# A DLRM top layer summed ahead in single matmuls, its blocks added by VectorE instead of GpSimd

### What does this kernel compute?

```python
e = jnp.stack([tbl_0[ids[:, 0]], ..., tbl_39[ids[:, 39]]], axis=1)      # 512 x 40 x 32
iidx, jidx = jnp.triu_indices(40, k=1)
z = jnp.einsum('bpd,pde,bpe->bp', e[:, iidx, :], bilinear_matrices, e[:, jidx, :])
h = jnp.concatenate([z, dense_ctx], axis=1)                             # 512 x 796
h = jnp.maximum(h @ W_top1 + b_top1, 0.0)                               # 512 hidden
h = jnp.maximum(h @ W_top2 + b_top2, 0.0)                               # 256 hidden
y = h @ W_top3
```

### What does the change do?

The six chunks are taken one by one: six rounds of four single matmuls, each behind every second group, where before a block took two matmuls. There are 24 matmuls as before, but 24 blocks instead of 12. ScalarE copies the four blocks of the first round, with the bias, as before. Every block of the other five rounds is added by VectorE to the part in SBUF, read straight from PSUM. GpSimd adds nothing. (`POOL_FROM = 50` lies behind the last group, so the GpSimd product in the diff is never used.)

```diff
-ROUNDS = [[0, 1], [2, 3], [4, 5]]
+
+ROUNDS = [[0], [1], [2], [3], [4], [5]]
+POOL_ROUNDS = []
+
+POOL_FROM = 50
...
-    look 3 9, inner 0 0, inner 0 1, dense 0, cross 2 0, cross 2 1, view 1 0..1, cross 4 0, view 1 2..3, cross 4 1
-    view 1 4..5, cross 3 0, cross 3 1, cross 4 2, cross 4 3, turn 5, inner 1 0, view 2 0..1, inner 1 1
-    view 2 2..3, cross 5 0, ahead 0 0 0, ahead 0 0 1, view 2 4..5, cross 5 1, cross 5 2, ahead 0 1 0, ahead 0 1 1
-    inner 2 0, inner 2 1, ahead 0 2 0, ahead 0 2 1, turn 6, cross 5 3, cross 6 0, ahead 0 3 0, ahead 0 3 1
-    cross 6 1, cross 6 2, cross 6 3, cross 6 4, turn 7, cross 6 5, view 3 0, cross 7 0, view 3 1, cross 7 1
-    view 3 2, cross 7 2, view 3 3, cross 7 3, view 3 4, cross 7 4, ahead 1 0 2, ahead 1 0 3, view 3 5, cross 7 5
-    inner 3 0, ahead 1 1 2, ahead 1 1 3, turn 8, inner 3 1, cross 8 0, ahead 1 2 2, ahead 1 2 3, cross 8 1
-    cross 8 2, ahead 1 3 2, ahead 1 3 3, cross 8 3, cross 8 4, cross 8 5, cross 8 6, turn 9, cross 8 7, view 4 0
-    cross 9 0, view 4 1, cross 9 1, view 4 2, cross 9 2, view 4 3, cross 9 3, view 4 4, cross 9 4, ahead 2 0 4
-    ahead 2 0 5, view 4 5, cross 9 5, inner 4 0, ahead 2 1 4, ahead 2 1 5, inner 4 1, ahead 2 2 4, ahead 2 2 5
-    cross 9 6, ahead 2 3 4, ahead 2 3 5, cross 9 7
+    look 3 9, inner 0 0, inner 0 1, dense 0, cross 2 0, cross 2 1, view 1 0..1, cross 4 0, ahead 0 0 0
+    view 1 2..3, cross 4 1, view 1 4..5, cross 3 0, ahead 0 1 0, cross 3 1, cross 4 2, ahead 0 2 0, cross 4 3
+    turn 5, inner 1 0, ahead 0 3 0, view 2 0..1, inner 1 1, view 2 2..3, cross 5 0, ahead 1 0 1, view 2 4..5
+    cross 5 1, cross 5 2, ahead 1 1 1, inner 2 0, inner 2 1, ahead 1 2 1, turn 6, cross 5 3, cross 6 0
+    ahead 1 3 1, cross 6 1, cross 6 2, ahead 2 0 2, cross 6 3, cross 6 4, ahead 2 1 2, turn 7, cross 6 5, view 3 0
+    cross 7 0, ahead 2 2 2, view 3 1, cross 7 1, view 3 2, cross 7 2, ahead 2 3 2, view 3 3, cross 7 3, view 3 4
+    cross 7 4, ahead 3 0 3, view 3 5, cross 7 5, inner 3 0, ahead 3 1 3, turn 8, inner 3 1, cross 8 0, ahead 3 2 3
+    cross 8 1, cross 8 2, ahead 3 3 3, cross 8 3, cross 8 4, ahead 4 0 4, cross 8 5, cross 8 6, ahead 4 1 4
+    turn 9, cross 8 7, view 4 0, cross 9 0, ahead 4 2 4, view 4 1, cross 9 1, view 4 2, cross 9 2, ahead 4 3 4
+    view 4 3, cross 9 3, view 4 4, cross 9 4, ahead 5 0 5, view 4 5, cross 9 5, inner 4 0, ahead 5 1 5, inner 4 1
+    ahead 5 2 5, cross 9 6, ahead 5 3 5, cross 9 7
...
+COPIED_ROUNDS = [0] + POOL_ROUNDS
+ADDED_ROUNDS = [r for r in range(len(ROUNDS)) if r not in COPIED_ROUNDS]
+
+
+def blocks_before(rounds, *what):
 
     old = [before_in_bank(*w) for w in what]
-    return max([ahead_number(*w[1:]) + 1 for w in old if w and w[0] == "ahead"], default=0)
+    return max([block_number(*w[1:]) + 1 for w in old if w and w[0] == "ahead" and w[1] in rounds], default=0)
+
+
+def block_number(r, n):
+
+    return NB1 * (COPIED_ROUNDS if r in COPIED_ROUNDS else ADDED_ROUNDS).index(r) + n
...
-            for r in range(1, len(ROUNDS)):
-                for n in range(NB1):
-                    pool.wait_ge(ahead_copied, ahead_number(r, n) + 1)
-                    if r > 1:
-                        pool.wait_ge(merged, NB1 * (r - 2) + n + 1)
-                    nc.gpsimd.tensor_tensor(h1_part[:, 0, n, :], h1_part[:, 0, n, :], h1_part[:, r, n, :],
-                                            ALU.add).then_inc(merged, 1)
...
+            def merge(r, n):
+
+                pool.wait_ge(ahead_copied, block_number(r, n) + 1)
+                if r > POOL_ROUNDS[0]:
+                    pool.wait_ge(merged, NB1 * (POOL_ROUNDS.index(r) - 1) + n + 1)
+                nc.gpsimd.tensor_tensor(h1_part[:, 0, n, :], h1_part[:, 0, n, :], h1_part[:, r, n, :],
+                                        ALU.add).then_inc(merged, 1)
+
...
-                elif what == "ahead" and at[2] == ROUNDS[at[0]][-1]:
+                elif what == "ahead" and at[0] in COPIED_ROUNDS and at[2] == ROUNDS[at[0]][-1]:
                     copy_ahead(at[0], at[1])
...
-                act.wait_ge(merged, NB1 * (len(ROUNDS) - 2) + n + 1)
+                if ADDED_ROUNDS:
+                    act.wait_ge(ahead_added, block_number(ADDED_ROUNDS[-1], n) + 1)
+                else:
+                    act.wait_ge(merged, block_number(POOL_ROUNDS[-1], n) - NB1 + 1)
                 act.wait_ge(h1_opened, n + 1)
                 nc.scalar.copy(h1_ps[n], h1_part[:, 0, n, :]).then_inc(h1_laid, 1)
             copy_z(ZC - 1)
...
+            def add_ahead(r, n):
+
+                dve.wait_ge(ahead_ready, ahead_number(r, n) + 1)
+                if r == ADDED_ROUNDS[0]:
+                    if POOL_ROUNDS:
+                        dve.wait_ge(merged, block_number(POOL_ROUNDS[-1], n) - NB1 + 1)
+                    else:
+                        dve.wait_ge(ahead_copied, n + 1)
+                else:
+                    dve.wait_ge(ahead_added, block_number(r, n) - NB1 + 1)
+                nc.vector.tensor_tensor(h1_part[:, 0, n, :], y_ps[:, bank("ahead", r, n), :], h1_part[:, 0, n, :],
+                                        ALU.add).then_inc(ahead_added, 1)
...
+                elif what == "ahead" and at[0] in ADDED_ROUNDS and at[2] == ROUNDS[at[0]][-1]:
+                    add_ahead(at[0], at[1])
...
-                    if blocks_before(("ahead", r, n)):
-                        pe.wait_ge(ahead_copied, blocks_before(("ahead", r, n)))
+                    if blocks_before(COPIED_ROUNDS, ("ahead", r, n)):
+                        pe.wait_ge(ahead_copied, blocks_before(COPIED_ROUNDS, ("ahead", r, n)))
+                    if blocks_before(ADDED_ROUNDS, ("ahead", r, n)):
+                        pe.wait_ge(ahead_added, blocks_before(ADDED_ROUNDS, ("ahead", r, n)))
```

More of the change, by code:

```diff
@@ L233, in products @@
             runs.append([t])
-    return runs + [[COPIED]]
+    return runs + ([[COPIED]] if m < POOL_FROM else [])
 PRODUCTS = [products(m) for m in range(N_GROUPS)]
@@ L259, in copies_before @@
     return max([w[0] + 1 for w in old if w and w[0] != "ahead" and w[1] == COPIED], default=0)
-def blocks_before(*what):
+COPIED_ROUNDS = [0] + POOL_ROUNDS
+ADDED_ROUNDS = [r for r in range(len(ROUNDS)) if r not in COPIED_ROUNDS]
+def blocks_before(rounds, *what):
     old = [before_in_bank(*w) for w in what]
-    return max([ahead_number(*w[1:]) + 1 for w in old if w and w[0] == "ahead"], default=0)
+    return max([block_number(*w[1:]) + 1 for w in old if w and w[0] == "ahead" and w[1] in rounds], default=0)
+def block_number(r, n):
+    return NB1 * (COPIED_ROUNDS if r in COPIED_ROUNDS else ADDED_ROUNDS).index(r) + n
 def ahead_number(r, n):
@@ L372, in build @@
         ahead_copied = sem("ahead_copied")
+        ahead_added = sem("ahead_added")
+        pool_product = sem("pool_product")
         merged = sem("merged")
@@ L448, in _, with multiply_copied @@
                     ).then_inc(rows_landed[c], 16)
-            for r in range(1, len(ROUNDS)):
-                for n in range(NB1):
-                    pool.wait_ge(ahead_copied, ahead_number(r, n) + 1)
-                    if r > 1:
-                        pool.wait_ge(merged, NB1 * (r - 2) + n + 1)
-                    nc.gpsimd.tensor_tensor(h1_part[:, 0, n, :], h1_part[:, 0, n, :], h1_part[:, r, n, :],
-                                            ALU.add).then_inc(merged, 1)
+            def multiply_copied(m):
+                pool.wait_ge(y_copied, m + 1)
+                nc.gpsimd.tensor_tensor(prod[:, m % PROD_SLOTS, COPIED, :], y_copy[:, m % COPY_SLOTS, :],
+                                        emb_t[:, view_place(TILES[m][COPIED][1]), :], ALU.mult).then_inc(pool_product, 1)
+            def merge(r, n):
[4 more added lines that the diff above has]
+                                        ALU.add).then_inc(merged, 1)
+            for what, *at in ORDER:
+                if what == "merge":
+                    merge(*at)
+                elif (what, *at) in GROUPS and group_number((what, *at)) >= POOL_FROM:
+                    multiply_copied(group_number((what, *at)))
         @block.scalar
@@ L489, in mix_view @@
                         read = max(group_number(("inner", p - VIEW_SLOTS, h)) for h in range(2))
+                        assert read < POOL_FROM
                         act.wait_ge(prod_ready, products_to(read + 1))
@@ L496, in copy_y @@
                 if m >= COPY_SLOTS:
-                    act.wait_ge(prod_ready, products_to(m - COPY_SLOTS + 1))
+                    if m - COPY_SLOTS < POOL_FROM:
+                        act.wait_ge(prod_ready, products_to(m - COPY_SLOTS + 1))
+                    else:
+                        act.wait_ge(pool_product, m - COPY_SLOTS - POOL_FROM + 1)
                 nc.scalar.copy(y_copy[:, m % COPY_SLOTS, :], y_ps[:, bank(m, COPIED), :]).then_inc(y_copied, 1)
@@ L580, in multiply @@
                 dve.wait_ge(y_ready, m + 1)
-                for run in PRODUCTS[m][:-1]:
+                for run in PRODUCTS[m]:
```

(27 more changed lines are left out.)

### What did one profiled run look like?

One profiled execution on the slowest core, in us unless ns is written; L12 is line 12 of the kernel. 1 busy time (PEld: TensorE's weight loads), 2 busy tenths in 40 slices (PEclk: granted clock), 3 DMA queues, 4 the chain that ended last, 5 costly groups with the idle time before them and its releaser, 6 DMA issues.

```text
span 192.5 us, 3327 instructions
## 1 busy us (share of the span) xinstructions
PE 175.6 (91%) x1336; PEld 52.1 (27%) x1337; DVE 154.5 (80%) x207; ACT 85.0 (44%) x129; POOL 106.8 (55%) x110
## 2 busy tenths in 40 slices
PE   7998999899997999999979999993998999998994
PEld 2343434222222222222121222220112132221462
DVE  1778999799999977879999978799899998655200
ACT  3459897428524563324245442322225444235311
POOL 4777787777777777777787787786000002222000
PEclk9999999999999999999999999999699999999999
DMA  5999999110000101011010000000000000000000
GB/s 154 347 405 393 376 393 365 33 19 14 10 14 15 17 14 14 10 17 14 13 14 13 11 14 14 17 11 0 0 5 0 0 0 0 3 0 2 0 0 4
DMA packets 8376, 13.20 MB, mean 69 GB/s; under 512 B 2572, under 2 KB 6032, under 8 KB 7976
## 3 DMA queue, kind: packets, MB, share of 16 engines
q1 hardware_dynamic: 5136, 11.29, 15.5%
q0 software_dynamic: 3072, 1.58, 5.1%
q10 hardware_dynamic: 152, 0.11, 0.2%
HBM read 12.97 MB, written 0.00 MB: 67 GB/s over the span
## 4 chain that ended last, share of the span: by engine, by line
PE 53%; DVE 35%; DMA 5%; ACT 3%; issue 2%; SPq 1%; ACTq 0%
DVE prod L588 24%; PE y_ps L677 15%; PE z_ps L687 11%; PE y_ps L703 11%; DVE prod L591 10%; PE y_ps L637 8%; DMA scratch<-in_small 5%; PE y_ps L724 2%; PE y_ps L760 2%; PE y_ps L756 2%; PE z_ps L637 1%; ACT scratch L467 1%; DVE emb_t L576 1%; ACT y_ps L540 1%; ACT scratch L472 1%
## 5 line engine op out<-in xcount | busy, mean ns | idle before, releaser
L445 POOL DMA_INDIRECT gathered<-in_table,rows_sb x96 | 95.6, 996 | 29.2 <-issue 29.0
L588 DVE TENSOR_TENSOR prod<-y_ps,emb_t 128x512 f32<-128x512 f32 (+1 forms) x108 | 91.1, 887 | 15.4 <-PE y_ps L677 15.4
L677 PE MATMUL y_ps<-emb_t,m_sb 32*128 32x512 f32 x400 | 57.7, 646 | 10.6 <-DVE prod L588 7.8
L687 PE MATMUL z_ps<-prod,sel_z_sb 128*32 128x512 f32 x400 | 53.9, 613 | 0.0
L499 ACT COPY y_copy<-y_ps 128x512 f32<-128x512 f32 x50 | 29.3, 587 | 51.2 <-PE y_ps L677 50.8
L591 DVE TENSOR_TENSOR prod<-y_copy,emb_t 128x512 f32<-128x512 f32 x50 | 38.6, 771 | 0.0
L677 PEld LDWEIGHTS y_ps<-emb_t,m_sb 32*128 32x128 f32 x400 | 16.2, 185 | 53.6 <-DVE prod L588 28.2
L455 POOL TENSOR_TENSOR scratch<-scratch 128x512 f32<-128x512 f32 x8 | 10.1, 1275 | 36.4 <-ACT scratch L513 36.4
L570 DVE TENSOR_SCALAR onehot<-scratch,row_of_sb 128x2048 bf16<-128x2048 int16 (+1 forms) x36 | 24.1, 734 | 3.7 <-PE y_ps L637 1.6
L637 PE MATMUL y_ps<-onehot,scratch 128*32 128x512 bf16 x374 | 25.3, 403 | 1.1 <-DVE onehot L570 1.1
L703 PE MATMUL y_ps<-z_sb,w_sb 128*128 128x512 f32 x48 | 23.8, 618 | 0.0
(11 more groups left out here) (41 smaller groups left out, 56.2 us busy)
## 6 DMA issues: line engine op xcount, KB each, us to landing
prod<-in_ids_rows SPq DMA_DIRECT2D x3, 1024.0 KB, 10.6
m_sb<-in_m_in SPq DMA_DIRECT2D x6, 512.0 KB, 11.2
w_sb<-in_w SPq DMA_DIRECT2D x1, 1792.0 KB, 10.9
gathered<-in_table,rows_sb POOLq DMA_INDIRECT x96, 2.4
scratch<-in_small SPq DMA_DIRECT2D x2, 640.0 KB, 6.6
scratch<-in_small SPq DMA_DIRECT2D x2, 512.0 KB, 6.2
w_sb<-in_w SPq DMA_DIRECT2D x1, 512.0 KB
m_sb<-in_m_in SPq DMA_DIRECT2D x1, 128.0 KB
```

What stands on the lines that cost most here:

```text
L445: pool.indirect_dma_start(out=gathered[:, g, u, :], out_offset=None, in_=table[:, :], in_offset=bass.IndirectOffsetOnAxis(ap=rows_sb[:, GA ...
L588: nc.vector.tensor_tensor(prod[:, m % PROD_SLOTS, t:t + n, :], y_ps[:, bank(m, t):bank(m, t) + n, :], emb, ALU.mult).then_inc(prod_ready, 1)
L677: mm = nc.tensor.matmul(y_ps[:, bank(m, t), :], m_sb[DIM * t:DIM * t + DIM, m, :], emb_t[DIM * t:DIM * t + DIM, x // CH, :], start=True, s ...
L687: mm = nc.tensor.matmul(z_ps[DIM * t:DIM * t + DIM, :], sel_z_sb[:, CH * (QZ - 1 - k):CH * (QZ - 1 - k) + DIM], prod[:, m % PROD_SLOTS, t, ...
```

### How long did it take before?

| | |
|---|---|
| median of 3 runs | 192.64 us (192.4 to 193.91) |
| profiled execution | 194.34 us, its span 192.5 us |
| TensorE (PE) busy | 175.6 us, 91% |
| VectorE (DVE) busy | 154.5 us, 80% |
| ScalarE (ACT) busy | 85.0 us, 44% |
| GpSimd (POOL) busy | 106.8 us, 55% |
| mean granted TensorE clock | 0.991 |

### Did it help?

The kernel now needs 2.8% less time.

The changed kernel takes 188.28 us (median of 4 runs, 187.06 to 188.51) against 193.27 us for the kernel before (median of 4 runs, 192.4 to 194.51); the ratio is 0.972, 95% interval 0.965 to 0.980. In a later set of runs, on chip 14, it was 187.06 against 192.52 us, ratio 0.972 (0.967 to 0.978). The profiled spans are 186.7 and 192.5 us. Executions over 1.5% above the fastest of their kernel count in the medians of time in this document, but not in its ratios and medians of spans.

What follows compares the result with a forecast made beforehand. VectorE was to be the bound nearly throughout. Waits of 14.0 us, restarts of 1.1 and the 4.5 stall go, 12.2 of additions and perhaps 1.4 of small waits come: 6 us less, 186.7 us, range 185.2 to 189.3.

Steps and rivals of the forecast that it cites:

- The stall: From 128 us, beside four queued GpSimd merges, one VectorE product takes 5.15 us instead of 0.60; these 4.5 us go.
- The waits for pairs: Mid-kernel, a pair (1.91 us) behind a group makes TensorE late; VectorE's 12 waits, 14.0 us in all, go.
- The additions: VectorE gets 20 additions of 128x512 from PSUM at 0.61 us each, adding 12.2 us.
- TensorE just ahead: Two groups with a single of 0.96 us take TensorE 5.1 us against 5.27 on VectorE, so its block is ready first.
- The time: Whole kernel: last product ends at 170.0 instead of 176.0 us, tail of 16.5 us stays; 6 us less, 186.7 us.
- The way to a slower kernel: Every handover still misses, 14.0 us of waits stay, additions come on top: +7.7 us, 200.3 us; slower by over 1%: 0.03.

### Why was the prediction right, and which of its terms were off?

Some words first. A pair is two first-layer matmuls behind one group, a single is one; to spread them is to put singles behind every second group. A merge is GpSimd's addition of one block to the part in SBUF. The stretch is the time from the start of the first product to the end of the last.

The forecast was 186.7 us (185.2 to 189.3) and faster by over 1%; the time came out at 188.28 us at first and 187.06 us in a later set, both 2.8% under the kernel before. **The main cause is that VectorE no longer stands still: the stall of 4.5 us beside GpSimd's merges is gone, and its waits for TensorE fell from 14.0 to 1.2 us, while the additions put only 12.0 us of work in their place.** The stretch became 6.1 us shorter (139.9 to 133.8 us).

Both halves of the change count, and each was measured alone. With the old pairs kept and VectorE adding instead of GpSimd, the kernel took 189.98 against 193.04 us, and on another chip 190.52 against 192.52 us: this is the gain from the end of the merges. On that other chip the full change took 187.06 us, and the intervals of the two ratios lie apart (0.985 to 0.994 and 0.967 to 0.978): this is the gain from spreading. How the gain divides is less certain:

| | end of the merges | spreading |
|---|---|---|
| stretches of the profiles | 4.0 us | 2.1 us |
| median spans on one chip | 2.5 us | 2.9 us |
| median times on one chip | 2.0 us | 3.5 us |

The stretches are the cleaner measure, and those of the two later kernels, 135.9 and 133.8 us, came out the same in two profiles each. But the kernel before has one profile, of an execution of 194.34 us, longer than its medians of 192.5 to 193.3. What the stall costs depends on where the end of the gathers meets VectorE's schedule. That end lies between 90.6 and 95.0 us behind the first product in the eight profiles; here, at 91.8, the merges caught a copied product 0.26 us after they began. A stall that costs less in most executions would explain the smaller figures for the merges, but no second profile shows it. The larger figures for spreading come from outside the stretch. The halves also do not simply add: spreading with GpSimd still merging made the kernel slower, 201.23 us.

Step by step:

- **The stall.** It was said that one product with both inputs in SBUF, 5.15 us beside four queued merges instead of 0.60, costs 4.5 us and goes. It went, and in the profiles leaving the merges out took 4.1 us from the stretch. It was the largest net term of the forecast's sum too, though it was listed after the waits. The term was read off one execution, and the medians give the end of the merges only 2.0 to 3.4 us. The reverse shows the mechanism harder: with spread singles and all 20 merges on GpSimd, 13 of them queued behind the gathers, one product lasted 16.91 us and the kernel took 201.23 us. The Trainium skill, "SBUF — State Buffer", section "Who interferes with whom", says that a VectorE instruction with two SBUF inputs contends with a GpSimd instruction that reads SBUF, and that one with at most one SBUF input, outside the performance modes that use two ports, does not. The traces agree: products that read PSUM kept their 1.82 us for two beside a merge of 1.28 us. The hold was not for one merge but for all that followed each other, 4 in one kernel and 13 in another.
- **The waits for pairs.** It was said that 14.0 us of waits in 12 places would go, as a pair makes TensorE late by more than VectorE can fill. They went: 1.2 us in 3 places are left, all in the first round, whose blocks ScalarE copies. But one of the 12, of 0.86 us, was no wait for a pair. It came from TensorE's slow return after the stall, while the stall hid the wait of 1.29 us for the pair at that place; with the merges left out, that wait shows.
- **The additions.** It was said that 20 additions cost 0.61 us each in full, 12.2 us in all, once VectorE is the bound. They take 0.60 us each between two starts, and the last product ended at 170.2 us where 170.0 was said. Taking them out again gains only 3.6 us (184.20 us for the kernel), since TensorE is then the bound and VectorE waits 8.4 us in 19 places. The two views fit together: what spreading buys is that 12 us of new work stand where 14 us of waits were.
- **TensorE just ahead.** It was said that two groups with one single take TensorE 5.1 us against 5.27 on VectorE. The single takes 1.05 us on the chain, not half of a pair's 1.91, so TensorE needs 5.19 and the margin is 1.5%, not 3%. This term was mis-sized without consequence for the time. VectorE is hardly ever idle behind the first round, so it did become the bound, but the race is so close that the chain that ended last runs over TensorE from 141.58 to 167.79 us. There each of the last three groups has a single behind it, and VectorE lost less than 0.3 us. From the chain of the changed kernel:

```profile
154.09 1.05 PE y_ps L760 x2
155.15 1.07 PE y_ps L730 x8
156.22 1.00 PE z_ps L742 x8
```

- **The time.** The forecast took its 6 us, read from a profile of 194.34 us, off the earlier median of 192.64 us; the measured medians differ by 5.0 and 5.5 us. The profiled spans differ by 5.8 us: 6.1 gained in the stretch, 0.3 lost before it, where the runs vary.
- **The way to a slower kernel** (every handover still missing, 200.3 us) did not come about: the handovers were met.

### What carries over to other kernels?

Work moved onto an engine that is close to being the bound can cost far less than its own length (here 3.6 us for 12) where that engine otherwise waits for another at short intervals; compare both engines' time for one period of the schedule (here 5.27 and 5.19 us for two groups), and cut the other engine's side work into pieces small enough that one never overruns the period. Before a helper engine takes "free" work, look at what it does when a backlog is released at once, and at which instructions of the bound engine stand beside it. Compare variants by the stretch between two fixed instructions when the part ahead of it varies from run to run, but profile the kernel before more than once too: a stall that depends on when two engines meet need not cost the same in every execution.

### What did the runs show of the hardware?

- A VectorE product of two SBUF operands that normally takes 0.68 us stayed in flight 16.91 us while GpSimd ran 13 back-to-back additions between SBUF buffers, and 5.24 us beside 4; it did not get in between two of them. That its record begins 0.45 us before that of the first of the 13 did not save it. Beside single additions of GpSimd, 1.28 us each, two products read from PSUM kept their 1.82 us.
- Over 15 us in which TensorE was busy for 1.46, its mean granted clock was 0.64; in the last 10 of them, with TensorE idle, it was 0.50, the 1.2 GHz level. In the kernel before, after TensorE had idled for 2.98 us, pieces of 1.00 and 1.07 us took 1.86 and 1.73 in a slice with a mean clock of 0.6. So a stall of VectorE also costs TensorE time behind it, here a further wait of 0.86 us.
- A first-layer matmul of 128x512 in fp32 took 1.05 us on the chain when alone and 0.955 in a pair. Why was not tried.
